# Reordered spills and packs in the first preparation, and zero products on TensorE in three places

### What is the reference?

```python
# x: (4, 512, 256), ctx: (4, 1601, 128); 16 heads of width 16
def _L0_xattn_ref(x, cross_input, ...):
    q, k, v = _heads(x @ Wq + bq), _heads(x @ Wk + bk), _heads(x @ Wv + bv)
    att = where(causal, einsum('bhqd,bhkd->bhqk', q, k) * scale, -inf)
    y = einsum('bhqk,bhkd->bhqd', softmax(att), v)
    qc, kc, vc = _heads(x @ Wcq + bcq), _heads(cross_input @ Wck + bck), _heads(cross_input @ Wcv + bcv)
    y = y + einsum('bhqk,bhkd->bhqd', softmax(einsum('bhqd,bhkd->bhqk', qc, kc) * scale), vc)
    return merge_heads(y) @ Wp + bp
...
x = x + _L0_xattn_ref(_layernorm(x), ctx, ...)
x = x + _L0_ffn_ref(_layernorm(x), ...)        # two layers of local attention and a gated MLP
x = x + _L1_xattn_ref(_layernorm(x), ctx, ctx, ...)   # cross attention
x = x + _L1_ffn_ref(_layernorm(x), ...)        # top-2 mixture of 8 experts
```

### Which lines change?

In the preparation of the first stage, SyncE spills everything of the first half (`job[2] == 0`), then packs the LEAD rows of that half, then spills the rest; the REST rows are packed at the start of `attend`. TensorE gets products of a zero matrix (`keep_warm`, 128x128 by 128x512 bf16) in both preparations: ahead of the first transposes, ahead of queries, and 14 behind the last job. In the last stage's opening one such product stands behind each look, in the bank of the running sums, whose clearing products move behind the opening.

```diff
-WARM_UP = 12
+WARM_UP, TILL_NEXT = 12, 14
...
                 for job in spilled:
-                    split.spill(sp, unit_of[job])
-                    task = by_name[job[1]], job[0], job[2]
-                    if cross is not None and task in now and unit_of[job] == last_unit[task]:
-                        ready(sp, *task)
-                        for rows in (LEAD, REST):
-                            pack(sp, *task, rows)
+                    if job[2] == 0:
+                        split.spill(sp, unit_of[job])
+                for task in now:
+                    ready(sp, *task)
+                    pack(sp, *task, LEAD)
+                for job in spilled:
+                    if job[2]:
+                        split.spill(sp, unit_of[job])
 
                 setup["ready"] = ready
-                if cross is None:
-                    for task in now:
-                        ready(sp, *task)
-                        pack(sp, *task, LEAD)
-                first = (now if cross is None else []) + [(it, "k", 0) for it in keys_stored]
+                first = now + [(it, "k", 0) for it in keys_stored]
...
                     if job == ("cT", 0):
+                        keep_warm(nc, ps[:, 7, :], k, 10)
                         pe.wait_ge(kv_in, n_kv)
...
                     bank, what = jobs.bank(job), job[0]
+                    if cross is not None and job[0] == "q" and job[1:] == (context.name, 0):
+                        keep_warm(nc, bank, k, 12)
+                    if cross is None and job[0] == "q":
+                        keep_warm(nc, bank, k, 3 if job[2] == 0 else 0)
...
                     ins.then_inc(jobs.made, 1)
+                if len(order) >= len(jobs.banks):
+                    pe.wait_ge(*jobs.taken_at(order[-len(jobs.banks)][0]))
+                keep_warm(nc, ps[:, jobs.banks[len(order) % len(jobs.banks)], :], k, TILL_NEXT)
...
+            for job, _ in opening:
+                make(job)
+                if groups[0][0].placed and job[0] == "look":
+                    keep_warm(nc, ps[:, AV_BANK, :], k, 1)
             for i in range(NT):
                 ins = nc.tensor.matmul(ps[:, AV_BANK, i * P:(i + 1) * P], k["sum_rows"][:], k["onesb"][:],
                                        start=True, stop=True)
-            for job, _ in opening:
-                make(job)
```

More of the change, by code:

```diff
@@ L453, in _ @@
                 setup["ones"](sp)
[L454 to L457, removed]
+                tasks = list(dict.fromkeys((by_name[job[1]], job[0], job[2]) for job in spilled))
                 now = [task for task in tasks if task[2] == 0]
```

### What did one profiled run look like?

How to read it: one execution, slowest core, us unless ns; L and a number is a source line. 1 busy time by engine, 2 the same in 40 slices (tenths; PEclk the granted TensorE clock), 3 DMA queues, 4 the chain that set the end, 5 groups by cost and what they waited for, 6 DMA issues and landing times. The chain is left out here.

```text
span 915.9 us, 16292 instructions; the slowest of 8 cores (896.4 to 915.9 us)
## 1 busy us (share of the span) xinstructions
PE 799.3 (87%) x4848; PEld 398.9 (44%) x4858; DVE 457.5 (50%) x785; ACT 471.4 (51%) x1010; POOL 165.1 (18%) x233
## 2 busy tenths in 40 slices
PE   5729998898988988999999998986799999898998
PEld 4304422223223354456655665652212222247898
DVE  3218686675653025754345457226858878004311
ACT  4515777777767823443434446133157888961121
POOL 4412021222201203321022032120100011013200
PEclk7959999999999998888888999997569999997999
DMA  7857600110101408200000000049400075205200
GB/s 147 121 122 121 96 14 16 40 40 16 38 1 21 110 5 252 61 1 2 0 1 1 1 1 1 1 76 143 61 1 2 9 153 156 93 1 151 58 1 12
DMA packets 55024, 49.19 MB, mean 54 GB/s; under 512 B 22313, under 2 KB 46014, under 8 KB 54942
## 3 DMA queue, kind: packets, MB, share of 16 engines
q1 hardware_dynamic: 54942, 48.16, 24.4%
HBM read 40.48 MB, written 6.05 MB: 51 GB/s over the span
## 5 line engine op out<-in xcount | busy, mean ns | idle before, releaser
L879 DVE TENSOR_REDUCE first_mx<-first_ps 128x2 f32<-128x1024 f32 (+4 forms) x136 | 144.0, 1095 | 77.3 <-PE first_ps L949 55.4
L854 ACT ACTIVATE first_prob<-first_ps 128x512 f32<-128x512 f32 (+4 forms) x272 | 135.0, 562 | 43.0 <-PE first_ps L975 30.4
L879 DVE TENSOR_REDUCE last_mx<-last_ps 128x2 f32<-128x1024 f32 (+1 forms) x104 | 117.7, 1180 | 35.5 <-PE last_ps L949 35.1
L854 ACT ACTIVATE last_prob<-last_ps 128x512 f32<-128x512 f32 (+1 forms) x208 | 112.2, 596 | 30.2 <-PE last_ps L975 29.2
L975 PE MATMUL last_ps<-last_late_qpack,last_late_kpack 112*128 112x512 bf16 (+1 forms) x208 | 67.7, 398 | 4.5 <-ACT last_prob L854 3.4
L975 PE MATMUL first_ps<-first_cross_qpack,first_cross_kpack 112*128 112x512 bf16 (+1 forms) x208 | 64.5, 383 | 5.5 <-ACT first_prob L854 4.1
L990 PE MATMUL last_ps<-last_prob,all_late_vals 128*17 128x512 f32 (+3 forms) x536 | 58.4, 509 | 0.8 <-ACT last_work L838 0.8
L990 PE MATMUL first_ps<-first_prob,first_cross_vals 128*17 128x512 f32 (+2 forms) x496 | 57.4, 536 | 0.7 <-ACT first_work L838 0.6
L949 PE MATMUL last_ps<-last_late_kpack,last_late_qpack 48*128 48x512 bf16 (+1 forms) x256 | 41.7, 385 | 10.0 <-DVE last_mx L879 9.4
L1931 PE MATMUL local_ps<-local_hnT,local_w 128*128 128x256 f32 (+1 forms) x192 | 49.1, 410 | 1.5 <-DVE local_hnT L1763 1.1
L975 PEld LDWEIGHTS last_ps<-last_late_qpack,last_late_kpack 112*128 112x128 bf16 (+1 forms) x208 | 17.0, 99 | 72.2 <-issue 69.8
(11 more groups left out here) (336 smaller groups left out, 1293.2 us busy)
## 6 DMA issues: line engine op xcount, KB each, us to landing
tail_w<-in_L_ffn_W SPq DMA_DIRECT2D x8, 1024.0 KB, 13.7
first_cross_kpack<-cross_kspill SPq DMA_DIRECT2D x24, 200.1 KB, 7.1
last_late_kpack<-late_kspill SPq DMA_DIRECT2D x24, 200.1 KB, 7.4
moe_w<-in_L_ffn_W SPq DMA_DIRECT2D x8, 512.0 KB, 8.5
local_w<-in_L_ffn_w SPq DMA_DIRECT2D x2, 1364.0 KB
late_kspill<-first_beside_parts SPq DMA_DIRECT2D x6, 300.8 KB, 3.7
first_work<-first_den_spill SPq DMA_DIRECT2D x28, 64.0 KB, 2.2
first_cross_qpack<-cross_qspill SPq DMA_DIRECT2D x24, 64.0 KB, 2.5
```

The lines of the kernel that those rows point to most:

```text
L854: nc.scalar.activation(prob[0:rows, i % PROBS, q0:T], ps[0:rows, SCORE_BANK + i % S2_RING, q0:T], ACT.Exp, scale=SCALE).then_inc(exp_done, 1)
L879: nc.vector.tensor_reduce(out, src, AX_X, ALU.max).then_inc(jobs.taken["dve"], 1)
```

### How long did it take before?

| | before |
|---|---|
| time, median of 2 runs | 917.49 us |
| time of the profiled execution | 917.43 us |
| its span, slowest core (core 4) | 915.9 us |
| spans of the 8 cores | 896.4 to 915.9 us |
| granted TensorE clock of the cores | 0.897 to 0.940 |
| TensorE busy | 799.3 us (87%) |
| VectorE busy | 457.5 us (50%) |
| ScalarE busy | 471.4 us (51%) |
| GpSimd busy | 165.1 us (18%) |

### What happened to the run time?

Faster: a run takes 3.0% less time than it did.

The change made the kernel faster: 895.31 us, the median of 11 runs (887.56 to 940.23), against 919.6 us for the kernel before, the median of 10 runs (911.7 to 944.28). The ratio is 0.9703, with a 95% interval of 0.9637 to 0.9768. It is no quotient of the two medians, as runs disturbed by a lower clock on one half of the chip are left out of it. The profiled execution took 891.42 us; its slowest core was core 3.

What follows compares the result with a forecast made beforehand. Two stretches were taken to bound the time: the pause between first preparation and its attention, and the last attention's opening. 917.5 - 15 (pause) - 1 (first queries' clock) - 4 (late opening) = 897.5 us, expected between 887 and 908.

Steps and rivals of the forecast that it cites:

- The pause ahead of the first look: Between first preparation and first attention: spilling queries at about 35.3 us and fewer packs open it near 47, saving 15 us.
- Moving the other rows: First attention: the remaining key and query rows are needed only by the scores, some 35 us later, so 0 us.
- Zero products ahead of the first queries: First preparation: zero products at 10 to 14 and 24 to 27 us raise the clock for the first queries, saving 1 us.
- The late opening: Last attention, clock 0.50 from 650 to 680 us: full clock would save 6 to 8 us; 4 us counted.
- The way to the slower side: Late opening: clock stays at half, zero products on TensorE's path cost 12 us; with lower clock elsewhere 918 us.
- The other half of that way: All cores: the earlier start shifts a further stretch of lower clock onto them, part of the way to 918 us.

### Why was the prediction right, and which term was too small?

The main cause of the gain is the order of SyncE's queue in the first preparation (a spill stores to DRAM, a pack reads back): the queries are spilled ahead of the packs, and the packs that the first look doesn't need come later. With that order alone the first look (the first product of the first attention) came at 46.1 us instead of 62.2, and the kernel took 0.985 of the time before. The second cause is the zero products of the last attention stage, which keep TensorE at its full clock: with the zero products alone the kernel took 0.9868 of the time before (0.9791 to 0.9944), and its late stretch (the last preparation and the last attention) 214.9 us instead of 225.6. The product of the two ratios, 0.972, agrees with what both together gave, 0.9703 (0.9637 to 0.9768). The forecast was 897.5 us, 20 us below the kernel before; measured were 895.31 us and a gain of some 27 us (0.0297 of 919.6). The two times are closer than the two gains, and that is luck: in the runs of the comparison the kernel before had a median of 919.6 us, and the forecast had started from 917.5.

- **The pause ahead of the first look, 15 us by the order and 1 us by the zero products.** It was 16.6 us in the mean of the cores, 62.2 to 45.6; on core 4, whose rows the forecast used, 63.9 became 48.0, and 48 to 49 was forecast. The order alone brought the look to 46.1 us and the zero products alone to 60.9, so the split of the sum was right too. Two steps on the way to that 48 were off and cancelled: on core 4 the packs of the queries' leading rows were issued by 42.7 us, and by 45 in the forecast, and the look came 5.3 us behind them, where the forecast had 3 to 4. Both halves of the reordering pay: with the twelve packs of the other rows (REST) put back into the preparation and the queries' spill still first, the look came at 53.2 us. Moving these packs is thus worth 7.6 us of the 16.6, and the earlier spill with the zero products the other 9.0. The Trainium skill, page "DMA: Bandwidth & Descriptors", section "Queues, rings and completion order", says that each DMA engine takes the descriptors of one ring in their order. The traces agree: before the change the queries' spill, issued behind the keys' twelve packs at 44.87 us, landed at 54.68, and with all key rows put back ahead of the queries' leading rows the look came some 9 us behind the issue of these rows (an estimate, core 4), against 4.7 us with only half of the key rows ahead.
- **Moving the other rows costs nothing.** Right: from the first look to the first score (the first product that needs these rows) it took 47.7 us before and after, though twelve packs more are issued in that time.
- **Zero products ahead of the first queries, 1 us.** About right, and the runs show why it isn't more. With the new order they brought the queries' spill from 33.1 to 30.5 us in the mean of the cores, but the first pack of the keys only from 34.2 to 33.8, since on six of eight cores it then waited for the landing of the keys' spill. The first look came 0.5 us earlier by them, 46.1 to 45.6; with the old order it was 1.3 us, 62.2 to 60.9.
- **The late opening, 4 us of a possible 6 to 8, "for the clock may not hold".** This is the term that was mis-sized. The clock held at 1.00 through the opening, but for a dip of a few us at its end on three cores, and the late stretch fell by 11.6 us: 4.6 in the opening, 3.6 in the scores and looks behind it, and 3.4 in the preparation ahead of it. The first two, 8.2 us, are the 6 to 8 us named, cut in half without a row for it. With the product behind each look alone taken out, opening and rest went back from 37.0 and 158.3 us to 41.7 and about 162.5 (the median of the cores); with it cut from 512 to 128 columns the opening was 41.5. The 3.4 us of the preparation were not in the sum at all. There the twelve placing products ahead of the first look took 4.44 us before, at a clock of 0.64 (core 4), and 2.91 after, at 1.00 (core 3). Without the preparation's zero products it took 21.0 us instead of 18.7; the three ahead of the queries and the fourteen behind them were not tried apart. The 1.1 us between 21.0 and the 22.1 before lie within the spread of the cores: 19.9 to 22.7 us in the three kernels without these products.
- **The way to the slower side: zero products in TensorE's way at half clock.** It did not come, because the clock held, and at the full clock these products are cheap: fourteen of them took 3.19 us, 0.23 each, beside VectorE's 1.1 us per look (26 in 28.66 us). Even with the zero products ahead of the opening taken out and those behind the looks kept, cores that came to their first look at 0.50 read 1.00 within 2 us and kept it, and the opening took 37.1 us. The other half of that way, a further stretch of lower clock that the earlier start shifts onto all cores, did not come either: six cores read about 0.81 between about 350 and 490 us before the change, two after it, and the number differs between runs whatever the kernel.

The range of 887 to 908 us held the time. What would have made it centred was to charge the full clock, once the change could buy it, to every stretch that the trace showed at 0.50, the preparation included.

### What carries over to other kernels?

A pause that every engine shares is set by one queue: read its issues in order and ask of each whether the next stage's first instruction needs it; what it doesn't need goes behind, its bytes as well as its issues. Where TensorE pauses briefly and often for another engine and the granted clock reads 0.50, filling the pauses with products of zeros can be worth the stretch's whole slowdown, if TensorE at the full clock has the time for them (here 0.23 us of 1.1 per look), and the gain reaches as far as the stretch at the lower clock did; a shorter product may not do (here one of 512 columns held the clock, and one of 128 in its place did not on most cores). Where a part of the kernel that the change doesn't touch varies from run to run, compare the starts of the stages on all cores rather than whole times.

### What did the runs show of the hardware?

Between about 350 and 490 us some cores run at a granted clock of about 0.81, and which ones differs from run to run. The slowest cores before (core 4) and after (core 3), then:

```profile
400.00:450.00 50.00, 46.11 (x249) 0.81 0.00 1
```

```profile
400.00:450.00 50.00, 46.15 (x231) 0.81 0.00 1
```

Core 5 of the kernel after had 1.00 in the same stretch, and its middle took 475.9 us against 497.1 for core 3. The Trainium skill, page "TensorE: Matmul & The Clock Gate", section "Part 1: The HAM clock gate (the "warmup" mystery)", gives such a level, 13/16 of the clock or 81.2%, and says that a peak-current limit takes a whole die to it when three or more of its cores run dense matmuls. The level agrees with the traces. The scope doesn't: before the change cores 0 and 1 were at 0.81 and cores 2 and 3 of the same die at 1.00; after it only cores 2 and 3 were low. Wherever cores fell in the eight traces, it was as one of the pairs 0 and 1, 2 and 3, 4 and 5, 6 and 7, which are also the pairs that work on the same batch; in two of the traces none fell, and in one all eight. It was not tried what decides which pair falls. Before the change the middle took 492.2 to 496.2 us on the six cores that fell and 474.7 and 480.2 on the other two, so it costs about as much as the larger half of this change. It gives none of the 26 us between the two slowest cores compared above, as both were in it.
